# The second routing inside the last MLP's stage, and other slots for attention's work

## The edit

A new function `perceptron_and_dispatch` takes the place of two stages. It walks quarters t of an MLP's sequence (two chunks each). At quarter t it also does, for each pair p of sequences, the piece of routing that belongs to d = t - 8p - 8: statistics at -3 and 0, their spread at 0, normalizing at 2 and 3, turns at 4 and 5, gate at 6, choosing at 7, 8 and 9, ranks at 10, slots at 11 and 12. 13 quarters follow the MLP's last one. GpSimd issues the 12 writes of pair p ahead of the root of pair p+2. The MLP reads attention's heads from SBUF in place, where before they went through a copy by DMA; ScalarE makes the high part of the activation with a second pass of the function, where VectorE made it by a cast; the exponential of the weights is taken once at the end, where it was taken for each pair; there are two buffers of rows for a pair, where there were three.

In the diff the loop over quarters stands for TensorE first and, behind `activate` (ScalarE) and `normalize` (VectorE), for VectorE. In both attentions, slots of several pieces of work are others, and the inverted sums have two buffers.

```diff
-    SCORES_AT = [0, 2, 4, 6, 10, 12, 16, 20]
-    WEIGH_AT = [4, 8, 14, 22]
-    BACK_AT = [6, 10, 16, 24] if window else [6, 11, 17, 26]
-    NORMALIZE_AT = [0]
-    TURN_AT = [4] if window else [2]
+    SCORES_AT = [0, 2, 3, 6, 10, 12, 16, 20] if window else [0, 1, 2, 6, 8, 12, 16, 19]
+    WEIGH_AT = [3, 9, 14, 22] if window else [4, 8, 14, 22]
+    BACK_AT = [8, 10, 18, 26] if window else [6, 13, 17, 28]
+    NORMALIZE_AT = [2] if window else [0]
+    TURN_AT = [3] if window else [2]
     LATENTS_AT = [4]
-    QUERIES_KEYS_AT = [6]
-    SPREAD_AT = [6]
-    PAIRS_AT = [10, 10, 12, 14, 16, 18, 20, 23] if window else [10, 10, 12, 16, 16, 18, 20, 23]
-    FIRST_AT = [12, 15, 17, 19, 20, 23, 25, 27] if window else [12, 14, 16, 18, 20, 22, 24, 26]
-    VALUES_AT = [28] if window else [29]
-    SHIFT_AT = [20, 28] if window else [20, 30]
+    QUERIES_KEYS_AT = [7] if window else [6]
+    SPREAD_AT = [7]
+    PAIRS_AT = [10, 10, 12, 15, 17, 18, 20, 25] if window else [10, 10, 12, 16, 16, 18, 20, 23]
+    FIRST_AT = [12, 15, 17, 20, 21, 21, 23, 26] if window else [12, 14, 16, 18, 20, 21, 24, 26]
+    VALUES_AT = [28]
+    SHIFT_AT = [25, 28] if window else [24, 30]
...
-    rsum = sb("rsum" + L, [TT, NT, 4], F32)
+    rsum = [sb(f"rsum{i}" + L, [TT, NT, 4], F32) for i in range(2)]
...
+def perceptron_and_dispatch(nc, sb, ps, sem, c, h, ao, B, packed, w_gate, b_gate, table):
...
+    QUARTERS = 4 * B + 13
+    STATS_AT, SPREAD_AT, NORMALIZE_AT, TURN_AT = {-3: 0, 0: 1}, 0, {2: 0, 3: 1}, {4: 0, 5: 1}
+    GATE_AT, ROWS_AT, ROUTE_AT, RANK_AT, SEND_AT = 6, {6: 0, 7: 1}, {7: 0, 8: 1, 9: 2}, 10, {11: 0, 12: 1}
...
+            root(0)
+            root(1)
+            for p in range(N):
+                send(p, range(T))
+                if p + 2 < N:
+                    root(p + 2)
...
+            for t in range(QUARTERS):
+                n, q = divmod(t, 4)
...
+                if n < B:
+                    up(n, 2 * q)
+                    up(n, 2 * q + 1)
+                    if n + 1 < B:
+                        turn_heads(n + 1, mlp_turns.get(q, ()))
+                if rows:
+                    turn_row(*rows[0])
+                if t > 0 and t <= 4 * B:
+                    down(*divmod(2 * t - 2, HC))
+                if rows:
+                    turn_row(*rows[1])
+                if t > 0 and t <= 4 * B:
+                    down(*divmod(2 * t - 1, HC))
+                if rows:
+                    turn_row(*rows[2])
+                if GATE_AT in now:
...
+                    gate(now[GATE_AT])
+                if RANK_AT in now:
+                    rank(now[RANK_AT])
...
+            def activate(n, m):
...
+                act.activation(g_hi[m % 4][:, 0:SP1], up_ps[m % 2][:, 0:SP1], ACT.Silu)
+                act.activation(g[m % 2][:, 0:SP1], up_ps[m % 2][:, 0:SP1], ACT.Silu).then_inc(act_done, 1)
...
+            def normalize(p, part):
+
+                dve.wait_ge(rstd_ready, p + 1)
+                if p >= BUFS and part == 0:
+                    dve.wait_ge(*sent(p - BUFS))
...
+            for t in range(QUARTERS):
+                n, q = divmod(t, 4)
+                if n < B:
+                    cut(n, 2 * q)
+                    cut(n, 2 * q + 1)
+                    if n + 1 < B:
+                        low(n + 1, mlp_turns.get(q, ()))
+                if q == 0 and 0 < n <= B:
+                    take(n - 1)
+                for p, d in pairs(t):
...
+                    if d in NORMALIZE_AT:
+                        normalize(p, NORMALIZE_AT[d])
+                    if d in ROUTE_AT:
+                        route(p, ROUTE_AT[d])
+                    if d in SEND_AT:
+                        send(p, SEND_AT[d])
...
-            stage(feed_forward, "mlp", c, B, 8, "once", ACT.Silu, 1.0, m_w, None, TokenRows(ao), False, h)
-        stage(dispatch, 1, c, h, None, B, None, w_g, b_g, top)
+            stage(perceptron_and_dispatch, c, h, ao, B, m_w, w_g, b_g, top)
```

More of the change, by code:

```diff
@@ L947, in divide @@
                 heads = work[ring.bank(f"B{g}")][0:TT, 0:NT * P].rearrange("p (t h c) -> p t h c", t=NT, c=32)
-                dve.reciprocal(rsum[:], heads[:, :, :, D]).then_inc(sums_inverted, 1)
+                dve.reciprocal(rsum[g % 2][:], heads[:, :, :, D]).then_inc(sums_inverted, 1)
                 dve.wait_ge(sums_inverted, 4 * b + g + 1)
                 dve.tensor_tensor(ao[:, bass.ds(NT * b, NT), 64 * g:64 * g + 64].rearrange("p t (h d) -> p t h d", h=4),
-                                  heads[:, :, :, 0:D], rsum[:].unsqueeze(3).to_broadcast([TT, NT, 4, D]), ALU.mult)\
+                                  heads[:, :, :, 0:D], rsum[g % 2][:].unsqueeze(3).to_broadcast([TT, NT, 4, D]), ALU.mult)\
                     .then_inc(drained["D"], 1)
@@ L1382, in _, with pairs, half, sent @@
                 table.plan(dve, before, total_ready, gate_ps, ks, js, plan_step)
+def perceptron_and_dispatch(nc, sb, ps, sem, c, h, ao, B, packed, w_gate, b_gate, table):
+    L = "_p"
+    HC = 8
+    W = HC * 512
+    E = table.experts
+    K = 2
+    BATCHES = 2
+    T, N = NT * BATCHES, B // BATCHES
+    BUFS = 2
+    xt_hi, xt_lo = ([sb(f"{n}{i}" + L, [P, 2, SP1], F32R) for i in range(2)] for n in ("xt_hi", "xt_lo"))
+    raw = sb("raw" + L, [P, W], F32)
+    w_hi, w_lo = (sb(n + L, [P, HC, 512], F32R) for n in ("w_hi", "w_lo"))
+    g = [sb(f"g{i}" + L, [P, SP1], F32) for i in range(2)]
+    g_hi, g_lo = ([sb(f"{n}{i}" + L, [P, SP1], F32R) for i in range(4)] for n in ("g_hi", "g_lo"))
+    xn = [sb(f"xn{i}" + L, [TT, T, table.width], F32) for i in range(BUFS)]
+    xs = [sb(f"xs{i}" + L, [TT, T, table.width], F32) for i in range(BUFS)]
+    rows_of = [xn, xs]
+    xt = sb("xt" + L, [P, 2, T * TT], F32)
+    g_w, bias = sb("g_w" + L, [P, 2, E], F32), sb("bias" + L, [TT, E], F32)
+    upto, ones = sb("upto" + L, [TT, TT], F32), sb("ones" + L, [TT, TT], F32)
+    order = sb("order" + L, [TT, T, E], F32)
+    logits, masked, equal, ranks, picked, both = (
+        sb(n + L, [TT, T, E], F32) for n in ("logits", "masked", "equal", "ranks", "picked", "both"))
+    hot = [sb(f"hot{k}" + L, [TT, T, E], F32) for k in range(K)]
+    best, first, place = ([sb(f"{n}{k}" + L, [TT, T], F32) for k in range(K)] for n in ("best", "first", "place"))
+    before = sb("before" + L, [TT, T + 1, E], F32)
+    slot = [[sb(f"slot{i}{k}" + L, [TT, T], I32) for k in range(K)] for i in range(BUFS)]
+    stats, mean_var = sb("stats" + L, [TT, T, 6], F32), sb("mean_var" + L, [TT, T, 2], F32)
+    var_eps, rstd, minus_half = (sb(n + L, [TT, T], F32) for n in ("var_eps", "rstd", "minus_half"))
+    shift, expo, denominator, share = (sb(n + L, [TT, T * N], F32) for n in ("shift", "expo", "denominator", "share"))
+    home = sb("home" + L, [TT, K, T * N], F32)
+    ks, js = sb("ks" + L, [TT, E, B], F32), sb("js" + L, [TT, E, table.blocks], F32)
+    turn_ps = [ps(f"turn_ps{i}" + L, [P, 512], F32) for i in range(2)]
+    up_ps = [ps(f"up_ps{i}" + L, [P, 512], F32) for i in range(2)]
+    y_ps = [[ps(f"y_ps{i}{k}" + L, [P, 512], F32) for k in range(2)] for i in range(2)]
+    gate_ps, rank_ps = (y_ps[i][1][0:TT, 256:256 + T * E] for i in range(2))
+    raw_loaded, w_high, w_low, pads_zeroed = (sem(n + L) for n in ("raw_loaded", "w_high", "w_low", "pads_zeroed"))
+    turned, xt_high, xt_low, taken = (sem(n + L) for n in ("turned", "xt_high", "xt_low", "taken"))
+    up_filled, act_done, g_low = (sem(n + L) for n in ("up_filled", "act_done", "g_low"))
+    down_done, y_taken = sem("down_done" + L), sem("y_taken" + L)
+    loaded, made, cleared, half_set = (sem(n + L) for n in ("loaded", "made", "cleared", "half_set"))
+    stats_done, aggr_done, var_ready, rstd_ready, xn_ready = (
+        sem(n + L) for n in ("stats_done", "aggr_done", "var_ready", "rstd_ready", "xn_ready"))
+    gate_filled, gate_taken, rank_filled, rank_taken = (
+        sem(n + L) for n in ("gate_filled", "gate_taken", "rank_filled", "rank_taken"))
+    step, hot_ready, shift_ready, exp_done = (sem(n + L) for n in ("step", "hot_ready", "shift_ready", "exp_done"))
+    xs_ready, slots_ready = sem("xs_ready" + L), sem("slots_ready" + L)
+    scattered = [sem(f"scattered{i}" + L) for i in range(BUFS)]
+    total_ready, plan_step = sem("total_ready" + L), sem("plan_step" + L)
+    MADE = 7
+    QUARTERS = 4 * B + 13
+    STATS_AT, SPREAD_AT, NORMALIZE_AT, TURN_AT = {-3: 0, 0: 1}, 0, {2: 0, 3: 1}, {4: 0, 5: 1}
+    GATE_AT, ROWS_AT, ROUTE_AT, RANK_AT, SEND_AT = 6, {6: 0, 7: 1}, {7: 0, 8: 1, 9: 2}, 10, {11: 0, 12: 1}
+    mlp_turns = {HC // 2 - 2: (0, 1), HC // 2 - 1: (2,)}
+    def pairs(t):
+        return [(p, t - 8 * p - 8) for p in range(N)]
+    def half(k):
+        return range(NT * k, NT * k + NT)
+    turns = [("M", 0, i) for i in range(NT)]
+    for t in range(QUARTERS):
+        if t // 4 + 1 < B:
+            turns += [("M", t // 4 + 1, i) for i in mlp_turns.get(t % 4, ())]
+        for p, d in pairs(t):
+            if d in TURN_AT:
```

(297 more changed lines are left out.)

## The program it belongs to

```python
# windowed attention, then the MLP on its heads
out = jnp.einsum('bhqk,bhkd->bhqd', attn, v)...
h = out @ W1.T
h = h * jax.nn.sigmoid(h)
return h @ W2.T
...
# top-2 routing: gate, two best experts, weights
gate_logits = jnp.einsum('bsd,de->bse', x, Wg) + bg
topk_w, topk_idx = jax.lax.top_k(gate_logits, TOP_K)
topk_w = jax.nn.softmax(topk_w, axis=-1)
...
h = h + _L1_attn_ref(_layernorm(h, axis=-1), ...)
h = h + _L1_ffn_ref(_layernorm(h, axis=-1), ...)
```

## The kernel as it stood

| what | value |
|---|---|
| time, median of 3 runs | 2869.6 us (2854.11 to 2871.59) |
| the profiled execution, its own time | 2873.31 us |
| its span | 2871.6 us |
| mean granted TensorE clock | 0.877 |
| PE busy | 2351.5 us (82%) |
| DVE busy | 1692.1 us (59%) |
| ACT busy | 1422.1 us (50%) |
| POOL busy | 635.4 us (22%) |

### One profiled run, no edit

How to read it: one execution, slowest core, us unless ns; L and a number is a source line. 1 busy time by engine, 2 the same in 40 slices (tenths; PEclk the granted TensorE clock), 3 DMA queues, 4 the chain that set the end, 5 groups by cost and what they waited for, 6 DMA issues and landing times. The chain is left out here.

```text
span 2871.6 us, 59666 instructions
## 1 busy us (share of the span) xinstructions
PE 2351.5 (82%) x18764; PEld 2048.8 (71%) x18764; DVE 1692.1 (59%) x4823; ACT 1422.1 (50%) x3333; POOL 635.4 (22%) x593
## 2 busy tenths in 40 slices
PE   6848999999988299958999899996999843399990
PEld 6736777777767299957777777774999733399990
DVE  6655656666548355555666665562555565378775
ACT  4427777777734244424655655553222221377770
POOL 0000000000006433331211221220000078354441
PEclk9969999999988599977988988897999855699995
DMA  5420000000003333312221122122000022477767
GB/s 166 122 73 3 1 1 1 1 1 1 1 7 96 106 119 111 105 27 60 62 62 61 58 60 63 59 59 78 20 19 24 1 61 66 132 214 222 215 191 241
DMA packets 157890, 213.35 MB, mean 74 GB/s; under 512 B 53095, under 2 KB 130683, under 8 KB 151932
## 3 DMA queue, kind: packets, MB, share of 16 engines
q1 hardware_dynamic: 63790, 136.33, 15.2%
q0 software_dynamic: 53856, 35.43, 5.2%
q10 hardware_dynamic: 40174, 40.72, 4.5%
HBM read 118.92 MB, written 86.11 MB: 71 GB/s over the span
## 5 line engine op out<-in xcount | busy, mean ns | idle before, releaser
L933 DVE TENSOR_REDUCE neg_max_a<-work_a 111x2 f32<-111x444 f32 (+2 forms) x896 | 419.5, 522 | 200.8 <-PE work_a L618 197.6
L793 ACT ACTIVATE probs_a<-score_t_a 111x446 f32<-111x446 f32 (+2 forms) x768 | 350.1, 525 | 113.0 <-PE score_t_a L650 111.5
L618 PE MATMUL work_a<-k_t_a,q_t_a 128*111 128x444 f32 (+2 forms) x896 | 325.6, 444 | 0.1
L650 PE MATMUL score_t_a<-q_t_a,k_t_a 128*111 128x112 f32 (+3 forms) x1536 | 325.1, 324 | 0.0
L647 PE MATMUL score_t_a<-mask_t_a,ident_bf 111*128 111x224 bf16 (+3 forms) x1024 | 255.8, 294 | 55.1 <-DMA q_t_a<-max_rows_a 24.4
L283 POOL TENSOR_TENSOR ln_rstd_a<-ln_var_eps_a,ln_minus_half_a 111x3 f32<-111x3 f32 x32 | 27.8, 870 | 1060.7 <-DVE ln_var_eps_a L272 1060.7
L613 PE MATMUL work_a<-mask_s_a,ident_bf 111*128 111x444 bf16 (+3 forms) x896 | 257.3, 301 | 3.2 <-DVE neg_max_a L933 0.8
L650 PEld LDWEIGHTS score_t_a<-q_t_a,k_t_a 128*111 128x111 f32 x1536 | 252.5, 201 | 7.3
L1668 PE MATMUL y_ps_e<-w_hi_e,g_hi_e 128*111 128x256 f32 x828 | 239.4, 289 | 0.8 <-DVE g_lo_e L1771 0.8
L1668 PE MATMUL y_ps_e<-w_lo_e,g_hi_e 128*111 128x256 f32 x828 | 232.6, 281 | 0.0
L1668 PE MATMUL y_ps_e<-w_hi_e,g_lo_e 128*111 128x256 f32 x828 | 232.5, 281 | 0.0
(11 more groups left out here) (263 smaller groups left out, 6227.9 us busy)
## 6 DMA issues: line engine op xcount, KB each, us to landing
raw_e<-in_e_w_dram SPq DMA_DIRECT2D x37, 1026.0 KB
top_x_rows<-switch_zeros ACTq DMA_DIRECT2D x16, 2117.2 KB
img<-in_x_dram SPq DMA_DIRECT2D x48, 384.0 KB, 3.4
raw_e<-in_f_w_dram SPq DMA_DIRECT2D x8, 2052.0 KB
x_now_e<-top_x_rows SPq DMA_DIRECT2D x37, 289.1 KB
y_c<-top_y_rows SPq DMA_DIRECT2D x32, 288.0 KB
switch_x_rows<-switch_zeros SPq DMA_DIRECT2D x1, 5328.0 KB
switch_y_rows<-xs_d SPq DMA_DIRECT2D x8, 666.0 KB
```

The source lines that it names most:

```text
L618: pe.matmul(both[0:TT], q_t[:, u, TT * i:TT * i + TT], k_t[:, first:first + w, K0[i]:K0[i] + NK[i]], start=False, stop=True, skip_group_ch ...
L650: got = pe.matmul(bank[0:TT, at:at + NQ[j]], k_t[:, key(u, w), TT * j:TT * j + TT], q_t[:, u, TT * j:TT * j + NQ[j]], start=False, stop=(a ...
L793: act.activation(probs[p % 3][:, k, 0:n], score_bank(p, k)[0:TT, 0:n], ACT.Exp, scale=SCALE)\
L933: dve.tensor_reduce(neg_max[g][:, i, at_pair, which[0]:which[0] + w], src[0:TT, 0:w * NK[i]].rearrange("p (h k) -> p h k", h=w), AX.X, ALU ...
```

## Measured

| | before | after |
|---|---|---|
| time, median | 2869.86 us (4 runs, 2854.11 to 2871.59) | 2733.3 us (4 runs, 2732.76 to 2744.99) |
| the profiled execution, its own time | 2873.31 us | 2733.27 us |
| its span | 2871.6 us | 2731.1 us |
| mean granted TensorE clock | 0.877 | 0.903 |

The account below looks back on a forecast made before the run. The routing was taken as bound by GpSimd's 96 indirect writes. MLP and routing: 286 + 40 + 61 = 387 us against 486, 99 less; attentions 8 us less; likeliest 2762 us, 8 in 10 between 2735 and 2800.

Parts of the forecast that it names:

- What stays behind the MLP: After the MLP's end: 15 us until pair 6's slots are ready, 40 us for 24 writes, 6 us for stage change: 61 us.
- What the MLP pays: Added to the MLP's 286 us: 30 us of TensorE's turns, gates and ranks for seven pairs, 10 us for stalls.
- The stalls: In the MLP: 10 us, since in-order VectorE cannot cut activations while waiting for a root behind a pair's writes.
- The forecast's way to a slower kernel: Each pair's 25 us chain stalls the MLP: 175 us instead of 40, near 2905 us; slower by over 1%: 0.02.
- The slots of attention: In both attentions: moved slots change only waits, 8 us of gain together; a wrong slot can lose as much.

## Review

### Why the forecast held in its main part and fell short in size

The forecast was 2762 us, between 2735 and 2800 us; 2733.3 us came out, 29 us less and just below the range. By the traces about 24 of these 29 us were missed in the attentions and 11 in the fused stage, less 5 us that the last experts took more. The main cause of the measured gain is the second routing's indirect writes, which bound a stage of 199 us of their own and now run on GpSimd under the MLP: MLP and routing together take 371.1 us instead of 481.3 us, 110 us less. With the fused stage alone the kernel took 2767.49 us, 0.965 of the kernel before (96 us less).

**What stays behind the MLP: right.** The forecast put 15 us until the second last pair's slots, 40 us for 24 writes and 6 us for the change of stage, 61 us. The trace has 14.6 us (2268.5 to 2283.1), 39.7 us and 6.4 us: 60.7 us. The 40 us had the writes' pace of 1.65 us behind them; the 15 us were an estimate without a sum, so that they came out is in part luck.

**What the MLP pays: too high by its stalls.** The forecast added 30 us of TensorE's turns, gates and ranks at full clock and 10 us of stalls. The MLP became 27.9 us longer: TensorE's busy time there grew by 31.9 us (267.2 us to 299.2 us), its idle time there fell by 4.0 us, and from 1985 us to the MLP's end TensorE shows no wait at all. The stalls were the mis-sized term: under the MLP GpSimd is done with a pair's writes 1.0 to 2.7 us before the next statistics let it take a root, so VectorE is not held up there. How little it would take is shown by the order of two calls: with the root of two pairs on put ahead of a pair's writes, these start 24 us after their slots are ready instead of 1 us, VectorE stands 134 us at six waits for their buffers, TensorE stands up to 19.7 us with it, and the kernel takes 2855.97 us, 0.997 of the kernel before. The forecast's way to a slower kernel was each pair's chain of 25 us stalling the MLP; this is a stall of that kind and size, by another wait, and it takes more than the whole gain of the fused stage. So that order is a condition of the gain.

**The last experts: not foreseen.** Their stage and the combination take 401.9 us instead of 396.7 us, and 405.6 us with the fused stage alone, while with the slots alone they take 397.0 us. It goes with the fused stage; its cause was not found.

**The slots of attention: the step that failed.** The forecast said that the moved slots change only waits, and put 8 us on both attentions together; they gave 32 us in the traces, and with the slots alone the kernel took 2838.02 us, 0.991 of the kernel before. The two halves have different causes.

- In the first attention the granted clock is 1.00 in both traces (between 330 and 628 us) and the gain is a wait: over the whole stage TensorE's idle time fell from 97.8 us to 76.8 us. Three units of scores now stand ahead of the turn of the normalized rows, where two did, and TensorE no longer waits 0.85 us for those rows in each iteration: 38.18 us became 37.25 us. With the score slots alone put back, the stage takes 680.2 us in one execution, 680.1 us before the change.
- In the second attention TensorE's idle time grew, from 100.8 us to 115.7 us, and the time fell by 16.5 us. What fell is TensorE's busy time, from 627.3 us to 595.9 us for the same products, as the granted clock rose from 0.84 to 0.88. The forecast read 505 busy of 560 us at 0.87 as room for fewer waits; the room was in the clock. Which of the moved slots raised the clock was not run apart. And the change took only part of the room: with the turn of the first maxima alone put back from slot 25 to 20 the kernel took 2693.01 us, 40 us less, with 567.1 us of busy and 104.3 us of idle time at 0.94. In slot 25 that turn makes TensorE wait 3.1 us for a transfer in each iteration, and some 6 us of work at half the full clock (1.2 of 2.4 GHz) follow the wait. The Trainium skill, "TensorE: Matmul & The Clock Gate", in its section "HAM oscillation — how this bites in real kernels", describes a loop in which a wait for a transfer puts the clock back to half in every iteration; the trace agrees, with 3.1 us of wait and 0.50 behind it in each iteration, and with 1.4 us in the same place and 1.00 behind it.

A long wait is not the only thing that the clock falls behind. In the kernel before it fell in some iterations of the second attention and less in others, with no wait over 1.2 us in either; one such pair of iterations took 46.3 us at 0.79 and 38.8 us at 0.94. Why was not settled.

### What to carry to other kernels

Work that bounds a stage on one engine can be moved under a stage that leaves this engine idle. Its price here was the added work on the engine that bounds there (28 us) and the tail that was left (61 us). On an in-order queue that serves two iterations, put first what can start now: here long writes ahead of a short operation that waits for the next iteration's data, where the other order cost 123 us. Judge a moved piece of work by the busiest engine's busy time as well as by its waits: one slot cost 40 us here, and 29 of them were the same products at a lower clock.

### What the runs showed of the hardware

GpSimd's root of 111 x 6 elements takes 1.36 us in the routing's own stage and in the tail, and 1.95 us under the MLP, seven times out of seven; its indirect writes take 1.35 us in both places. The 1.65 us from one write to the next held too, but for a few of up to 1.94 us, whatever ran on the other engines.

Two executions of a stage with the same number of products and nearly the same idle time can differ by 8% in time: the second attention took 728.1 us at a granted clock of 0.84 before, and 671.4 us at 0.94 with the one slot put back to 20, with 100.8 and 104.3 us of idle TensorE.

The clock can fall although TensorE shows no idle time. Under the MLP it fell to half, and came back within 4 us, behind three of the seven gates of the routing, each 24 small products that take 2.4 us. The periods of two MLP sequences with such a fall took 38.2 to 38.3 us, two without 36.7 and 36.8 us. One of them, a gate and the stretches around it:

```profile
2108.67 2.41 PE L1574 MATMUL y_ps_p<-g_w_p,xt_p 128*111 128x6 f32 x24
```

```profile
2108.00:2111.00 3.00, 3.00 (x33) 3.00 (x31) 0.34 (x2) 0.79 (x3) 2.39 (x3) 1.00 0.30 72
2111.00:2115.00 4.00, 4.00 (x19) 3.95 (x19) 0.52 (x2) 1.62 (x5) 3.39 (x3) 0.58 0.35 74
2115.00:2119.00 4.00, 4.00 (x32) 4.00 (x31) 2.07 (x9) 2.08 (x7) 3.32 (x3) 1.00 0.28 68
```

The runs do not show why four other gates are followed by no fall.
